# Separate PSUM rings for attention scores and their maxima, in halves and pairs, with the weighing three units behind

## What was changed

Scores and maxima no longer share a ring. Each half of a score pair (one head, one bank) is now placed, waited for and exponentiated by itself, on a ring of three single banks (1, 2, 3), which also holds most of the bench work. Maximum pairs turn between banks 4-5 and 6-7, with the gates and counts, which VectorE reads, among them. Bank 0 holds only the weighed sums. The 16 opening maxima turn over three pairs (2, 4, 6). The weighing follows three units behind. Projections, turns and v come ahead of the weighing in a unit, other bench work after it. The tables that place the other work have new numbers.

```diff
-SHIFT_AT = 3
-USES_AT = {"turn": 5, "project0": 6, "project2": 20, "v": 31,
-           "sums of before": 2, "sums": 24, "tokens": 12, "logits": 15, "gates": 17, "counts": 23}
-USES_LATER = {"turn": 5, "project0": 6}
-FIRST_LATER = {"measure first": 3, "measure second": 4, "aggregate": 5}
-STEPS_AT = {"measure first": 0, "measure second": 0, "aggregate": 0, "invert before": 2, "invert": 25,
-            "top": 17, "below": 17, "first": 20, "place": 22, "loc": 25}
+IN_FRONT = ('project', 'turn', 'v')
+BEHIND = 3
+SHIFT_AT = (2, 4, 3, 5)
+USES_AT = {'turn': 7, 'project0': 8, 'project2': 14, 'v': 31, 'sums of before': 3, 'sums': 24, 'tokens': 9, 'logits': 17, 'gates': 18, 'counts': 25}
+USES_LATER = {'turn': 1, 'project0': 3}
+FIRST_LATER = {'measure first': 0, 'measure second': 0, 'aggregate': 0}
+STEPS_AT = {'measure first': 0, 'measure second': 0, 'aggregate': 0, 'invert before': 5, 'invert': 25, 'top': 18, 'below': 18, 'first': 21, 'place': 25, 'loc': 26}
...
-        def ring_order():
-            order = [("max", q, j) for q in range(2) for j in range(UNITS)]
-            for q in range(ALL_QUADS):
-                for j in range(UNITS):
-                    order.append(("scores", q, j))
-                    if q + 2 < ALL_QUADS:
-                        order.append(("max", q + 2, j))
-            return order
...
-        def wait_ring(pe, item):
-            if RING_AT[item] >= 3:
-                kind, q, j = RING_ORDER[RING_AT[item] - 3]
-                pe.wait_ge(scores_used if kind == "scores" else max_used, q * UNITS + j + 1)
...
+        WEIGHED_BANK, SINGLE_BANKS, PAIR_BANKS = 0, (1, 2, 3), (4, 6)
+        FILL_BENCH, FILL_PAIRS = (0, 1), (2, 4, 6)
+        READ_BY_VECTOR = ("gates", "counts")
+        def bank_order():
...
+                        unit = [("half", q, j, 0), ("max", q + 2, j), ("half", q, j, 1)]
+                        if (g, j) in uses and uses[g, j][0] in IN_FRONT:
+                            unit.append(uses[g, j])
+                        if g % 2 == 0 and j == BEHIND:
+                            unit.append(("weighed", q // 2))
+                        if (g, j) in uses and uses[g, j][0] not in IN_FRONT:
+                            unit.append(uses[g, j])
+                        for what in unit:
+                            if what[0] == "weighed":
+                                order.append((what, (WEIGHED_BANK,)))
+                            elif what[0] == "max" or what[0] in READ_BY_VECTOR:
+                                if what[0] != "max" or what[1] < ALL_QUADS:
+                                    first = PAIR_BANKS[pairs % 2]
+                                    order.append((what, (first, first + 1)))
+                                    pairs += 1
+                            else:
+                                order.append((what, (SINGLE_BANKS[singles % 3],)))
+                                singles += 1
...
         def wait_bench(pe, what):
...
+            if what in BANK_AT:
+                for earlier in holders_of(what):
                     pe.wait_ge(*bench_done(earlier))
...
         def exponential(act, q, j):
             tile, par = divmod(j, 2)
-            bank = ring_bank(("scores", q, j))
-            act.wait_ge(scores_placed, q * UNITS + j + 1)
-            nc.scalar.activation(probs[:, tile, par::2, :], psum[:, bank:bank + 2, :], ACT.Exp, scale=SCALE
-                                 ).then_inc(scores_used, 1)
+            for half in range(2):
+                act.wait_ge(scores_placed, 2 * (q * UNITS + j) + half + 1)
+                nc.scalar.activation(probs[:, tile, par + 2 * half, :], psum[:, BENCH["half", q, j, half], :], ACT.Exp,
+                                     scale=SCALE).then_inc(scores_used, 1)
...
             for g in range(QUADS):
                 q = b * QUADS + g
                 for j in range(UNITS):
-                    score_pair(pe, q, j)
+                    score_half(pe, q, j, 0)
                     if q + 2 < ALL_QUADS:
                         max_pair(pe, q + 2, j)
+                    score_half(pe, q, j, 1)
                     if q == 0 and j < 2:
-                        keep_array_busy(pe, 4, 1)
+                        keep_array_busy(pe, 4, 0)
+                    ahead = (g, j) in uses and uses[g, j][0] in IN_FRONT
+                    if not ahead:
+                        weigh_behind(pe, q * UNITS + j)
...
-                    if j >= 2:
-                        weigh(pe, q, (j - 2) // 2, j % 2)
-                    elif q > 0:
-                        weigh(pe, q - 1, TT - 1, j)
+                    if ahead:
+                        weigh_behind(pe, q * UNITS + j)
```

More of the change, by code:

```diff
@@ L1077, in dve_experts, with half_done @@
                     add_expert(dve, n)
-        def ring_order():
-            order = [("max", q, j) for q in range(2) for j in range(UNITS)]
-            for q in range(ALL_QUADS):
-                for j in range(UNITS):
-                    order.append(("scores", q, j))
-                    if q + 2 < ALL_QUADS:
-                        order.append(("max", q + 2, j))
-            return order
[L1093 to L1098, removed]
-        def wait_ring(pe, item):
-            if RING_AT[item] >= 3:
-                kind, q, j = RING_ORDER[RING_AT[item] - 3]
-                pe.wait_ge(scores_used if kind == "scores" else max_used, q * UNITS + j + 1)
+        def half_done(q, j, half):
+            return scores_used, 2 * (q * UNITS + j) + half + 1
         def use_at(b, use):
@@ L1112, in step_at @@
             return STEPS_AT[step] + (FIRST_LATER[step] if b == 0 and step in FIRST_LATER else 0)
+        FILL_USES = {(0, 2): ("turn", 1), (0, 3): ("project", 1, 0), (0, 4): ("project", 1, 1), (0, 5): ("project", 1, 2),
+                     (0, 6): ("project", 1, 3), (0, 7): ("v", 1), (1, 1): ("shift", 0)}
         def batch_bench(b):
@@ L1118, in batch_bench @@
                 if b * QUADS + g + 1 < ALL_QUADS:
-                    uses[g * UNITS + SHIFT_AT] = ("shift", b * QUADS + g + 1)
+                    uses[g * UNITS + SHIFT_AT[g]] = ("shift", b * QUADS + g + 1)
             if b > 0:
@@ L1130, in batch_bench @@
             return {divmod(at, UNITS): use for at, use in uses.items()}
-        def bench_order():
-            order = [(("turn", 1), 0)] + [(("project", 1, c), (c + 1) % 2) for c in range(4)] + [(("v", 1), 1)]
-            order.append((("shift", 0), 0))
+        WEIGHED_BANK, SINGLE_BANKS, PAIR_BANKS = 0, (1, 2, 3), (4, 6)
+        FILL_BENCH, FILL_PAIRS = (0, 1), (2, 4, 6)
+        READ_BY_VECTOR = ("gates", "counts")
+        def bank_order():
+            order, bench, pairs, singles = [], 0, 0, 0
+            for q in range(2):
+                for j in range(UNITS):
+                    first = FILL_PAIRS[(q * UNITS + j) % 3]
+                    order.append((("max", q, j), (first, first + 1)))
+                    if (q, j) in FILL_USES:
+                        order.append((FILL_USES[q, j], (FILL_BENCH[bench % 2],)))
+                        bench += 1
             for b in range(BATCH):
@@ L1140, in bench_order @@
                     for j in range(UNITS):
[L1141 to L1148, removed]
+                        unit = [("half", q, j, 0), ("max", q + 2, j), ("half", q, j, 1)]
[16 more added lines that the diff above has]
+                                singles += 1
+            for what in (("sums", ALL_PAIRS - 1), ("tokens", BATCH - 1), ("logits", BATCH - 1)):
+                order.append((what, (SINGLE_BANKS[singles % 3],)))
+                singles += 1
+            first = PAIR_BANKS[pairs % 2]
+            return order + [(("counts", BATCH - 1), (first, first + 1))]
         def bench_done(what):
             kind, n = what[:2]
+            if kind == "half":
+                return half_done(*what[1:])
+            if kind == "max":
+                return max_used, n * UNITS + what[2] + 1
             if kind == "weighed":
@@ L1168, in bench_done, with holders_of @@
                                                 else projection_at(n, what[-1]))
-        BENCH_ORDER = bench_order()
-        BENCH = dict(BENCH_ORDER)
+        BANK_ORDER = bank_order()
+        BANK_AT = {what: at for at, (what, banks) in enumerate(BANK_ORDER)}
+        BENCH = {what: banks[0] for what, banks in BANK_ORDER}
         BENCH |= {("turn", 0): 2, ("v", 0): 7} | {("project", 0, c): 3 + c for c in range(4)}
+        def holders_of(what):
+            held = []
+            for bank in BANK_ORDER[BANK_AT[what]][1]:
+                for at in range(BANK_AT[what] - 1, -1, -1):
+                    if bank in BANK_ORDER[at][1]:
+                        if BANK_ORDER[at][0] not in held:
+                            held.append(BANK_ORDER[at][0])
+                        break
+            return held
         def wait_bench(pe, what):
-            at = BENCH_ORDER.index((what, BENCH[what])) if (what, BENCH[what]) in BENCH_ORDER else 0
```

(65 more changed lines are left out.)

## What the kernel has to compute

```python
x = x + 0.5 * ffn(layernorm(x))   # argmax routing to 16 experts, 256 slots each, relu, weighted by the gate
x = x + attention(layernorm(x))   # 16 heads of 8, rotary q and k, softmax over 512 keys
x = x + 0.5 * ffn(layernorm(x))
# attention, for each of the 8 batches and 16 heads:
scores = einsum('bhqd,bhkd->bhqk', q, k) / sqrt(8)      # 512 x 512
out = einsum('bhqk,bhkd->bhqd', softmax(scores), v)
```

## Baseline

| what | value |
|---|---|
| time, median of 3 runs | 586.73 us (585.93 to 587.5) |
| profiled execution, its own time | 585.26 us |
| its span | 583.4 us |
| TensorE matmul busy | 532.3 us, 91% |
| VectorE busy | 436.6 us, 75% |
| ScalarE busy | 367.4 us, 63% |
| GpSimd busy | 367.4 us, 63% |
| granted TensorE clock, mean | 0.996 |

### Profiler output for the unedited kernel

How to read it: one execution, slowest core, us unless ns; L and a number is a source line. 1 busy time by engine, 2 the same in 40 slices (tenths; PEclk the granted TensorE clock), 3 DMA queues, 4 the chain that set the end, 5 groups by cost and what they waited for, 6 DMA issues and landing times.

```text
span 583.4 us, 13215 instructions
## 1 busy us (share of the span) xinstructions
PE 532.3 (91%) x4991; PEld 291.4 (50%) x4991; DVE 436.6 (75%) x941; ACT 367.4 (63%) x520; POOL 367.4 (63%) x576
## 2 busy tenths in 40 slices
PE   8889989899879989999999999999999998999995
PEld 8869889664222323322332322332333232789995
DVE  6736554489978899889989989988899980246663
ACT  3524433012778887888888888888888889034442
POOL 2177778649566676787787787765633514227775
PEclk9989999999999999999999999999999999999999
DMA  9925542351242231141151051141140200124441
GB/s 265 253 60 153 170 150 58 101 150 50 74 170 79 72 112 40 52 151 39 39 167 38 23 161 58 39 130 56 38 117 33 57 20 27 35 67 141 147 129 34
DMA packets 50754, 54.77 MB, mean 94 GB/s; under 512 B 7462, under 2 KB 35903, under 8 KB 50690
## 3 DMA queue, kind: packets, MB, share of 16 engines
q1 hardware_dynamic: 44188, 42.77, 25.0%
q0 software_dynamic: 4096, 8.18, 4.8%
q10 hardware_dynamic: 2406, 2.96, 1.5%
HBM read 32.84 MB, written 18.15 MB: 87 GB/s over the span
## 4 chain that ended last, share of the span: by engine, by line
PE 51%; ACT 16%; POOL 9%; issue 8%; DVE 1%; DMA 1%; POOLq 0%; SPq 0%; DVEq 0%
ACT probs L1673 15%; PE psum L1687 14%; PE psum L1664 7%; PE psum L946 7%; PE psum L1597 6%; PE psum L926 6%; PE psum L370 3%; POOL prep_xn L1401 2%; POOL prep_y L1192 2%; PE psum L1443 2%; DVE neg_max L1610 1%; POOL prep_rstd L1393 1%; PE psum L1702 1%; PE psum L1459 1%; PE psum L906 1%
## 5 line engine op out<-in xcount | busy, mean ns | idle before, releaser
L1610 DVE TENSOR_REDUCE neg_max<-psum 128x2 f32<-128x1024 f32 x256 | 303.4, 1219 | 32.5 <-PE psum L1597 29.7
L1673 ACT ACTIVATE probs<-psum 128x1024 f32<-128x1024 f32 x256 | 256.9, 1022 | 58.3 <-PE psum L1664 56.3
L1687 PE MATMUL psum<-probs,v_ring 128*32 128x256 f32 x2048 | 163.6, 390 | 5.3 <-issue 3.3
L1597 PE MATMUL psum<-qk_ring 24*128 24x512 f16 x512 | 98.4, 384 | 17.9 <-ACT probs L1673 14.1
L1664 PE MATMUL psum<-qk_ring 26*128 26x512 f16 x512 | 99.3, 384 | 2.2 <-DVE neg_max L1610 1.5
L1664 PEld LDWEIGHTS psum<-qk_ring 26*128 26x128 f16 x512 | 24.1, 90 | 107.9 <-issue 66.9
L1687 PEld LDWEIGHTS psum<-probs,v_ring 128*32 128x32 f32 x2048 | 41.6, 108 | 57.5 <-issue 47.6
L946 PE MATMUL psum<-w_sb,hidden 128*128 128x128 f32 x512 | 66.6, 275 | 0.0
L946 PEld LDWEIGHTS psum<-w_sb,hidden 128*128 128x128 f32 x512 | 64.1, 192 | 1.6
L926 PE MATMUL psum<-slot_xn_t,w_ring 128*128 128x256 f32 x256 | 62.2, 386 | 0.9 <-ACT slot_xn_t L953 0.9
L957 ACT ACTIVATE hidden<-psum 128x512 f32<-128x512 f32 x64 | 36.3, 589 | 29.1 <-PE psum L926 29.1
(11 more groups left out here) (195 smaller groups left out, 592.2 us busy)
## 6 DMA issues: line engine op xcount, KB each, us to landing
w_ring<-w SPq DMA_DIRECT2D x32, 256.0 KB, 2.8
qk_ring<-qk_rows SPq DMA_DIRECT2D x31, 256.0 KB, 2.7
qk_rows<-parts SPq DMA_DIRECT2D x46, 128.0 KB
proj<-proj SPq DMA_DIRECT2D x24, 128.0 KB, 2.0
slots<-stage ACTq DMA_DIRECT2D x4, 584.0 KB, 3.0
slot_rows<-slots SPq DMA_DIRECT2D x16, 146.0 KB, 2.3
probs<-x SPq DMA_DIRECT2D x8, 256.0 KB, 5.1
y_rows<-new_rows SPq DMA_DIRECT2D x16, 128.0 KB, 2.2
```

What stands on the lines that cost most here:

```text
L1597: i = nc.tensor.matmul(psum[:, ring_bank(("max", q, j)) + pair, :], qk_ring[rows, g, 0, tile * P:(tile + 1) * P], qk_ring[rows, g, 1, :], ...
L1610: nc.vector.tensor_reduce(neg_max[:, q % 2, 2 * par:2 * par + 2, tile], psum[:, bank:bank + 2, :], AX.X, ALU.max, negate=True).then_inc(ma ...
L1673: nc.scalar.activation(probs[:, tile, par::2, :], psum[:, bank:bank + 2, :], ACT.Exp, scale=SCALE).then_inc(scores_used, 1)
L1687: i = nc.tensor.matmul(psum[32 * head:32 * head + 32, BENCH["weighed", pair], columns], v_ring[:, q % QUADS, tile, head, :], probs[:, tile ...
```

## Measured

Faster: a run takes 2.6% less time than it did.

The changed kernel took 573.06 us (median of 5 runs, 569.72 to 574.39) against 587.05 us beside it: a ratio of 0.9741, 95% interval 0.9713 to 0.9769, 14 us faster. Its profiled execution was its fastest, 569.72 us with a span of 567.8 us. All of the difference lies in the attention stage: the first exponential starts at 145.9 us before and at 145.8 us after, the last at 494.9 and 479.7 us, and from the end of the last exponential to the end of the span it is 87.5 us in both.

What follows compares the result with a forecast made beforehand. The prediction took the common ring's loop to set the attention stage's pace. VectorE's floor allowed at most 32 us; fuller ScalarE capped the gain near 20 us, 12 expected: 575 us, between 561 and 592, with a 0.67 chance of faster.

Steps and rivals of the forecast that it cites:

- That the common ring set the pace, by a loop of exponential, maximum, weighing and scores over two units: Attention stage: with no engine full, this loop takes 2.33 us for two units; other work lengthens it to 1.36 us each.
- That cutting the loop is enough: Attention stage: with maxima waiting for VectorE alone and scores for ScalarE alone, VectorE could run nearly full, saving at most 32 us.
- That two exponentials of 512 columns cost 150 ns more than one of 1,024, up to 26 us in 240 us, and so make ScalarE as full as VectorE: ScalarE, attention: about 1,170 ns against 1,022 ns per unit, raising its busy time from 200 to at most 226 of 240 us.
- That VectorE's floor is 218 of 240 us and two engines above 90% leave part of the gain: Attention stage: VectorE's floor allows 9%, 32 us at most; jitter of two nearly full engines, with TensorE in order, keeps some.
- That the sum is 12 us of a possible 20: Whole attention stage: gain capped near 14 us in the 240 us window, or 20 us in all, of which 12 expected.
- That weighing three units behind costs under 1 us: End of the attention stage: the later weighing adds under 1 us.

## Looking back

### Why the prediction was right in its time, and where it failed

The forecast was 575 us (561 to 592), and 573.06 us was measured, 14 us less than before. **The main cause** is the separate PSUM rings for scores and maxima together with the new unit numbers of the other work. Either without the other gains nothing: rings and halves at the old numbers took 587.7 to 588.5 us, everything but the rings and halves 587.2 us, against 587 us before. Together they took 579.9 us, and 573.06 us with the new order of weighing and other work within a unit.

- *That the common ring set the pace, by a loop of exponential, maximum, weighing and scores over two units:* right in kind. Two units without other work took 2.40 us before; after, ScalarE can pass two in 1.96 us, but VectorE's reductions, which start every 1.13 us in its longest unbroken row, allow 2.25 us. With both old waits put back on the new rings two units took 2.55 us, and the kernel 607.3 us. TensorE's weight loads for maxima no longer wait for exponentials (25.5 us in 240 us before, and the matmuls themselves 10.5 us), nor those for scores for reductions (26.3 us).

- *That cutting the loop is enough:* this is the step that failed. The forecast made its sum from the rings alone, and gave the new places of the other work no price at all. With the rings and halves alone the kernel took 587.73 us, and a unit took 1.39 us in the middle of the stage, as before. The saved time went into new and longer waits at the other work. Matmuls of other work then waited 12.3 us in 240 us for their inputs or banks, against 3.4 us before and 4.4 us in the changed kernel. Among them are 3.8 us for shifts that GpSimd makes, since the work at the old numbers came up before its inputs, and 3.1 us for reductions before the gates and counts, which had moved to the maxima's ring (no such wait before in either case). The counts also hold up the next maximum. In one place of the kernel with the new rings, the old numbers and the new order, TensorE stood 1.43 us for a reduction, and ScalarE 1.26 us behind it, since the second half of the scores stands behind the maximum in program order. That TensorE takes matmuls strictly in order is what makes one late input stop both readers. The Trainium skill, "PSUM — Partial Sum Buffer", section "Engine vs sequencer instructions", says that matmuls start and complete in program order; the trace agrees, by that wait of 1.43 us, which the next score half sat out too.

- *That two exponentials of 512 columns cost 150 ns more than one of 1,024, up to 26 us in 240 us, and so make ScalarE as full as VectorE:* the mechanism is real, the term was sized by durations where the pace of a full queue was wanted; the forecast did say that overlap could make it less. A half lasts 597 ns, but halves follow each other after 489 ns; two whole ones in a row take 1.94 us and one lasts 1.02 us, so they follow after 0.92 us. The price is 0.98 - 0.92 = 0.06 us a unit in a full queue; by busy time it is 194.5 / 186.5 - 173.5 / 173 = 0.04 us, or 10 us in 256 units, where the forecast's 150 ns make 38. Split on the old ring, with nothing else changed, the exponentials made the kernel 6 to 7 us slower (593.74 against 587.71 us). From the two paces, an instruction more costs about 0.06 us. The Trainium skill, "Vector Engine (DVE) Microarchitecture Reference", section 5.2 "Measured stream behaviour on trn2", gives the scalar engine 0.833 ns per column and about 98 ns an instruction; here the slope agrees, (0.92 - 0.489) us / 512 = 0.84 ns, and the fixed part is smaller.

- *That VectorE's floor is 218 of 240 us and two engines above 90% leave part of the gain:* near. After the change VectorE is busy 226 us and ScalarE 220 us of 240 us, and in those 240 us VectorE's reductions hold 27% of the chain of waits, more than any other work, where they held under 2% before.

- *That the sum is 12 us of a possible 20:* the size was right by luck. The cap of 20 us came from the oversized price of the halves, and the 12 us were put down to jitter. In fact rings and halves alone were worth 0, with the new numbers some 6 to 7 us, and the order within the unit another 7 to 9 us (579.94 to 573.06 us).

- *That weighing three units behind costs under 1 us:* right, and it gains nothing either. The changed kernel with the weighing two behind took 572.09 us, though TensorE then waited 22.3 us in 240 us for exponentials before a weighing, against 1.3 us.

What stays open: which of the new unit numbers matter most. Only the counts at unit 23 were followed in a trace; no run moved one entry alone. Nor did a run separate the rings from the halves, or from the move of the bench work to the three single banks. That the old waits undo the gain on the new rings is shown by the 607.3 us; that the scores need half banks is not shown.

### What to carry to other kernels

When two consumers share a ring of PSUM buffers, look in the waits for one consumer's matmuls waiting for the other's reader; giving each its own ring removed that here. But a schedule that is counted in units is tuned to the pace of the unit: after the pace or a bank's owner changes, every piece of other work has to be placed again, and a run with the old places can hide the whole gain. In an in-order engine, put work that is ready (here the weighing) ahead of work whose inputs are just being made; here that paid 7 us, but only once the unit numbers had been changed (at the old ones 587.87 us with it and 587.73 us without). Price a split instruction by the distance between starts in a full queue, not by its duration.

### What the runs showed of the hardware

Back-to-back reductions of 128 x 1024 from PSUM each show 1,216 ns, but thirteen in a row take 14.73 us, so one starts (14.73 - 1.22) / 12 = 1.13 us after the other. Durations overstate the pace here as with the exponentials.

The granted TensorE clock, 1.00 throughout this stage before, fell in places after. The windows of the kernel after (busy us and count of TensorE, its weight loads, VectorE, ScalarE and GpSimd, then the clock as a share of the full one, the DMA share and GB/s):

```profile
145.00:150.00 5.00, 3.22 (x24) 1.35 (x22) 4.93 (x14) 2.27 (x4) 4.10 (x7) 0.87 0.29 79
150.00:155.00 5.00, 4.54 (x33) 1.02 (x29) 4.66 (x5) 3.39 (x8) 4.55 (x6) 0.50 0.24 65
...
175.00:180.00 5.00, 4.15 (x37) 0.98 (x37) 2.73 (x3) 2.75 (x6) 3.94 (x7) 0.66 0.01 2
180.00:185.00 5.00, 5.00 (x60) 1.89 (x56) 4.96 (x6) 4.84 (x11) 2.62 (x5) 1.00 0.55 175
```

0.50 is the lower of its two levels, 1.2 GHz. TensorE had idled just before: 1.78 us before 147.61 us, 1.88 us before 175.85 us. At the lower level eight weighing matmuls took 1.08 us instead of 0.64. The kernel before had a like stall of 1.97 us, before 163.65 us, and its clock stayed at 1.00, so a stall alone doesn't decide it. All five runs of the kernel after show a mean clock of 0.971 to 0.980. The runs of the kernel before range from 0.977 to 0.996, and their times go with it: 584.9 to 586.1 us in four at 0.996, 588.6 to 590.1 us in six at 0.977. At the same clock the change is therefore worth more than the 14 us: at 0.976 the kernel after took 571.7 and 573.1 us, about 17 us less than the kernel before at 0.977. No run changed the clock alone.
